# Mixture-of-experts layer behind a linear recurrence: tokens sorted through DRAM by scattering rows, units listed in four classes

**Profile.** The page is one execution under the profiler, slowest core; times in us unless marked ns, Lnnn a source line. Parts: engine busy times, 40 slices in busy tenths (PEclk is TensorE's granted clock), DMA queues, the critical chain, the costliest instruction groups (busy, mean ns, idle before and its releaser), DMA issues.

```text
span 206.2 us, 3425 instructions
## 1 busy us (share of the span) xinstructions
PE 156.8 (76%) x1077; PEld 130.7 (63%) x1077; DVE 127.9 (62%) x334; ACT 88.0 (43%) x271; POOL 130.7 (63%) x145
## 2 busy tenths in 40 slices
PE   7683987999928999898996997877687858898000
PEld 2241964665616988898995996776676747887000
DVE  6899959998497995967671555442473343410490
ACT  2793347243832340464653354443344424452510
POOL 5465835334970556877877877777777878772240
PEclk9999599999985999999999699999999999999855
DMA  4899300113000001111111111111111123212952
GB/s 134 232 389 409 143 0 14 41 51 102 2 0 3 0 2 29 51 49 43 51 38 54 51 52 52 41 38 51 51 51 38 43 46 51 51 54 89 312 172 64
DMA packets 16265, 16.20 MB, mean 79 GB/s; under 512 B 2076, under 2 KB 13852, under 8 KB 16252
## 3 DMA queue, kind: packets, MB, share of 16 engines
q1 hardware_dynamic: 13756, 10.92, 16.1%
q0 software_dynamic: 2496, 5.12, 9.4%
HBM read 11.38 MB, written 4.65 MB: 78 GB/s over the span
## 4 chain that ended last, share of the span: by engine, by line
PE 31%; DVE 24%; POOL 17%; DMA 10%; issue 8%; DVEq 4%; ACT 2%; SPq 1%
POOL y_rows L402 9%; POOL xg L394 8%; PE bank L1046 8%; PE bank L1059 7%; DMA xg<-xn_rows,tok_u 5%; DVEq L756 4%; PE bank L946 3%; PE bank L932 3%; DVE xs L822 3%; DVE xn L563 2%; DMA t<-y_rows 2%; DVE zs L631 2%; PE bank L1032 2%; PE bank L883 2%; DMA xs<-in_x 2%
## 5 line engine op out<-in xcount | busy, mean ns | idle before, releaser
L517 ACT ACTIVATE he<-bank,wring 128x128 f32<-128x128 f32 x156 | 44.7, 368 | 60.1 <-PE bank L1046 56.2
L394 POOL DMA_INDIRECT xg<-xn_rows,tok_u x39 | 44.5, 1142 | 15.0 <-issue 11.3
L402 POOL DMA_INDIRECT y_rows<-ys,dest_u x39 | 40.6, 1042 | 11.9 <-issue 10.1
L1046 PE MATMUL bank<-xgt,wring 128*128 128x128 f32 x312 | 43.3, 283 | 0.0
L1059 PE MATMUL bank<-wring,he 128*128 128x128 f32 x312 | 42.1, 279 | 0.4 <-DVE ys L750 0.4
L738 DVE COPY wring<-exw_s 128x1156 f32 x39 | 30.9, 793 | 13.7 <-issue 8.5
L1059 PEld LDWEIGHTS bank<-wring,he 128*128 128x128 f32 x312 | 38.7, 195 | 0.6 <-DVE ys L750 0.6
L1046 PEld LDWEIGHTS bank<-xgt,wring 128*128 128x128 f32 x312 | 38.7, 195 | 0.3 <-DVE xs L716 0.2
L750 DVE TENSOR_TENSOR ys<-bank,wring 128x128 f32<-128x128 f32 x39 | 11.4, 291 | 36.3 <-PE bank L1059 36.2
L1032 PE MATMUL bank<-ident,xg 128*128 128x128 f32 x39 | 12.1, 311 | 18.4 <-DMA xg<-xn_rows,tok_u 12.5
L1032 PEld LDWEIGHTS bank<-ident,xg 128*128 128x128 f32 x39 | 5.6, 143 | 23.1 <-issue 15.6
(11 more groups left out here) (169 smaller groups left out, 209.8 us busy)
## 6 DMA issues: line engine op xcount, KB each, us to landing
exw_s<-in_exw SPq DMA_DIRECT2D x1, 4112.0 KB, 16.4
t<-y_rows SPq DMA_DIRECT2D x8, 256.0 KB, 4.8
xs<-in_x SPq DMA_DIRECT2D x4, 256.0 KB, 3.6
xn_rows<-xn SPq DMA_DIRECT2D x4, 256.0 KB, 2.2
out_x<-xs SPq DMA_DIRECT2D x3, 256.0 KB, 2.2
xg<-xn_rows,tok_u POOLq DMA_INDIRECT x39, 2.9
y_rows<-ys,dest_u POOLq DMA_INDIRECT x39, 2.3
shw_s<-in_shw SPq DMA_DIRECT2D x1, 514.0 KB, 5.1
```

The lines of the kernel that those rows point to most:

```text
L394: pool.indirect_dma_start(xg[:, b, :], None, xn_dram, bass.IndirectOffsetOnAxis(tok_u[:, u:u + 1], 0)).then_inc(gathered[b], 16)
L402: pool.indirect_dma_start(y_dram, bass.IndirectOffsetOnAxis(dest_u[:, u:u + 1], 0), ys[:, b, :], None).then_inc(scattered[b], 16)
L517: act.activation(he[:, b, c, :], HU[b][c // 2][:, c % 2 * P:c % 2 * P + P], ACT.Silu, bias=wring[:, b, OB1 + c:OB1 + c + 1]).then_inc(h_ma ...
L1046: ins = pe.matmul(HU[b][c // 2][:, c % 2 * P:c % 2 * P + P], wring[:, b, c * P:c * P + P], xgt[:, b, :], start=True, stop=True)
```

**Starting point.**

| what | value |
| --- | --- |
| time, 3 executions | 205.69 to 207.1 us, median 206.78 us |
| span of the profiled execution | 206.2 us |
| busy: PE, DVE, ACT, POOL | 156.8, 127.9, 88.0, 130.7 us |
| PE, two layers of a unit (L1046, L1059) | 43.3 and 42.1 us |
| POOL, gathers (L394) and scatters (L402) | 44.5 and 40.6 us, 39 of each |
| ACT, a unit's four activations (L517) | 44.7 us, 368 ns each |
| DVE, copies of weights (L738), of transposed rows (L742), of results (L750) | 793, 281 and 291 ns each, 39 of each |
| chain that ended last, by engine | PE 31%, DVE 24%, POOL 17%, DMA 10%, issue 8% |

**Task.**

```python
# 1. linear recurrence, 64 complex states
xn = layernorm(x)
Bu = einsum('bti,ni->btn', xn, B_re + 1j * B_im) * gamma
s[t] = lam * s[t - 1] + Bu[t]                       # associative_scan over 1024 steps
x = x + (s @ C.T).real + xn @ D.T
# 2. mixture of experts, E = 8 experts, the K = 2 best, hidden size I = 512
xf = layernorm(x).reshape(-1, 128)
gates = softmax(relu(xf @ Wr1 + br1) @ Wr2 + br2)
tg, ti = top_k(gates, 2)
tg = softmax(tg / 2)
out = silu(xf @ Ws1 + bs1) @ Ws2 + bs2              # shared layers
for e in range(8):
    h = silu(xf @ We1[e] + be1[e]) @ We2[e] + be2[e]
    out = out + sum(tg * (ti == e), -1)[:, None] * h
x = x + out
```

**Patch.**

- Each group's 4 x 128 x 2 rows are scattered once, as they are routed, to `sorted_rows` in DRAM, at a position that is the expert's own region plus the row's rank in it. A row carries its first choice and its destination in two more columns. SyncE then copies a unit's 128 contiguous rows with an ordinary DMA.
- Units are listed in four classes by the group whose rows complete them, in three segments of 9, 8 and 22 units, so that units of complete rows can start before the later groups are placed; results of groups 0 to 2 are loaded, weighed and added between later units.
- The input matrix is applied once a group; ScalarE exchanges the halves.
- The shared layers' first layer is a plain float32 product for all groups (before, groups 1 to 3 were split into high and low parts in three products), and their pieces, of all groups, stand before the units, but for the second layer of the last group.
- The top two of the gates come from `max` and `max_index` per tile; the second normalization and the copy of a unit's transposed rows move from VectorE to ScalarE. Loops over units are written out.

```diff
-    xn_dram = nc.dram_tensor("xn_rows", [TOKENS, C], F32, kind="Internal").ap()
+    xs_dram = nc.dram_tensor("sorted_rows", [E * CAP + SPARE * P, ROW], F32, kind="Internal").ap()
+SEGMENTS = ((2, 9, 1), (3, 8, 2), (4, UNITS - 17, CLASSES))
+DONE = (24, 24, 31, 35)
+WEIGH_AT = (30, 32, 36)
+ADD_AT = (34, 35, 38)
 # sync
+            for s, (groups, n_units, _) in enumerate(SEGMENTS):
+                sp.wait_ge(tabled_units, 2 * (s + 1))
+                sp.load(row_regs[0:SEG_REGS[s]], row_i[0:1, SEG_AT[s]:SEG_AT[s] + SEG_REGS[s]])
...
+                for g in range(groups):
+                    sp.wait_ge(spread[g], 16 * GB)
+                for u in range(START_OF[s], START_OF[s] + n_units):
+                    if u >= AHEAD:
+                        sp.wait_ge(dest_made, u - AHEAD + 1)
+                    sp.dma_start(xg[:, u % AHEAD, :], xs_dram[bass.ds(rows[u - START_OF[s]], P), :]).then_inc(gathered[u % AHEAD], 16)
+                    if u == DONE[0] + AHEAD - 2:
+                        load_results(0)
+                        load_results(1)
+            load_results(2)
...
+            for n, (i, done) in enumerate(((TILES - TG, DONE[3]), (TILES - 2, UNITS))):
+                for b in range(RESULTS):
+                    sp.wait_ge(scattered[b], 16 * len(range(b, done, RESULTS)))
+                sp.dma_start(yt[:, i:i + 2, :, :], y_view[:, i:i + 2, :, :]).then_inc(ld_last[n], 16)
 # gpsimd
-            for u in range(UNITS + LAG):
-                if u < UNITS:
-                    gather(u)
-                if u >= LAG:
-                    scatter(u - LAG)
+            def spread_x(g, j):
+                if j == 0:
+                    pool.wait_ge(placed, 2 * (g + 1))
+                pool.indirect_dma_start(xs_dram, bass.IndirectOffsetOnAxis(pos_u[:, g, j:j + 1], 0),
+                                        xr[:, TG * g + j % TG, :], None).then_inc(spread[g], 16)
...
+            for j in range(GB):
+                spread_x(GROUPS - 1, j)
+            for u in range(UNITS):
+                scatter(u)
 # scalar
+            def swap_halves(g):
+                act.wait_ge(bu_done, g + 1)
+                act.copy(t2[0:NS, g, :], HB[g % 2][NS:P, :])
+                act.copy(t2[NS:P, g, :], HB[g % 2][0:NS, :]).then_inc(swapped, 1)
+            def take_x(u):
+                act.wait_ge(turned_x, u + 1)
+                act.copy(xgt[:, u % RING, :], TB[:, 0:P]).then_inc(xgt_made, 1)
 # vector, in this order
+            choose(0)
+            residual(2)
+            put(0)
+            residual(3)
+            choose(1)
+            put(1)
+            tally(0)
+            table(0)
+            offsets(first_regs, SEG_AT[0], SEGMENTS[0][1])
+            choose(2)
+            put(2)
+            tally(1)
+            choose(3)
+            put(3)
+            tally(2)
+            table(1)
...
+            set_weights(offs[0], 0)
+            set_weights(offs[1], 1)
+            weights_of_choice()
+            add_shared(0)
+            offsets(next_regs, SEG_AT[1], SEGMENTS[1][1])
+            list_classes(2)
+            list_rows(2)
+            mark_past(2)
+            add_shared(1)
...
+            add_shared(2)
+            take_x(0)
+            for u in range(UNITS):
+                if u + 1 < UNITS:
+                    take_x(u + 1)
+                if u:
+                    take_y(u - 1)
...
 # tensor
-            for j in range(BLOCKS):
-                ins = pe.matmul(LB[:, P:P + 2 * UNITS], in_row[:, j, :], from_who[:, j, :, :]...)
+            for g in (1, 2):
+                for i in range(TG):
+                    shared_1(IC * (g + 1) + i)
+                    shared_2(g, range(i, i + 1))
+            turn_x(0)
+            for u in range(UNITS):
+                if u + 1 < UNITS:
+                    turn_x(u + 1)
+                up(u)
+                if u:
+                    down(u - 1)
+            down(UNITS - 1)
+            shared_2(GROUPS - 1)
```

More of the change, by code:

```diff
@@ L40 @@
 TOKENS = TILES * P
-BLOCKS = K * TILES
 UNITS = K * TOKENS // P + E - 1
 RING = 3
[L44 to L48, removed]
+RESULTS = 8
+AHEAD = 8
+ROW = C + 2
+CAP = TOKENS + P
+SPARE = E - 1
+PADS = E + SPARE
 FINE = 32
@@ new lines, in seq_moe_kernel @@
+        counts = sb("counts", [P, 2, CLASSES, E])
+        caps = sb("caps", [P, LISTED + 1])
+        prev = sb("prev", [P, LISTED + 1])
+        fresh = sb("fresh", [P, LISTED + 1])
+        over = sb("over", [P, LISTED])
+        taken = sb("taken", [P, E])
+        units_to = sb("units_to", [P, LISTED + 1])
+        first_row = sb("first_row", [P, LISTED + 1])
+        row_step = sb("row_step", [P, LISTED])
+        past = sb("past", [P, max(SEG_REGS), LISTED])
+        stepped = sb("stepped", [P, max(SEG_REGS), LISTED])
@@ L192, in seq_moe_kernel @@
+        RT = bank[2]
+        CARRY = RT[:, GT - 1:GT]
+        LB = [RT[:, 0:TILES * E], RT[:, 0:TILES * E], RT[:, 0:TILES * E], bank[7][:, 0:TILES * E]]
         TB, YB = bank[3], bank[4]
+        RANK = [TB[:, g * GB * E:(g + 1) * GB * E] for g in range(GROUPS)]
+        COUNT = [TB[:, GROUPS * GB * E + s * 16:GROUPS * GB * E + s * 16 + E] for s in range(CLASSES)]
         YF = (bank[5], bank[7])
[L194 to L197, removed]
+        RH = bank[6]
@@ L271, in _, with load_results @@
-            for g in range(GROUPS - 1):
+            sp.wait_ge(pads_made, 3)
+            sp.dma_start(spare_view, pad_rows[:, E:, :]).then_inc(spare_stored, 16)
+            def load_results(g):
+                for b in range(RESULTS):
+                    sp.wait_ge(scattered[b], 16 * len(range(b, DONE[g], RESULTS)))
+                sp.dma_start(yt[:, tiles(g), :, :], y_view[:, tiles(g), :, :]).then_inc(ld_y[g], 16)
+            pad_regs = [sp.alloc_register(f"pad{e}") for e in range(E)]
+            row_regs = [sp.alloc_register(f"row{n}") for n in range(max(SEG_REGS))]
@@ new lines, in _ @@
+            for s, (groups, n_units, _) in enumerate(SEGMENTS):
+                sp.wait_ge(tabled_units, 2 * (s + 1))
+                sp.load(row_regs[0:SEG_REGS[s]], row_i[0:1, SEG_AT[s]:SEG_AT[s] + SEG_REGS[s]])
+                rows = [sp.snap(r, min_val=0, max_val=E * CAP + (SPARE - 1) * P) for r in row_regs[0:n_units]]
+                if s == len(SEGMENTS) - 1:
+                    sp.wait_ge(padded_at, 1)
+                    sp.load(pad_regs, pad_i[0:1, 0:E])
+                    for e in range(E):
+                        at = sp.snap(pad_regs[e], min_val=0, max_val=E * CAP - P)
+                        sp.dma_start(xs_dram[bass.ds(at, P), :], pad_rows[:, e, :]).then_inc(pads_stored, 16)
+                    sp.wait_ge(pads_stored, 16 * E)
+                    sp.wait_ge(spare_stored, 16)
+                for g in range(groups):
[7 more added lines that the diff above has]
+                        load_results(1)
@@ L276, in _ @@
+            sp.wait_ge(summed, 3)
+            sp.dma_start(out_view[:, tiles(2), :], acc[:, tiles(2), :]).then_inc(stored, 16)
+            for n, i in enumerate(range(TILES - TG, TILES, 2)):
+                sp.wait_ge(finished, n + 1)
                 sp.dma_start(out_view[:, i:i + 2, :], acc[:, i:i + 2, :]).then_inc(stored, 16)
             sp.wait_ge(stored, 16 * (GROUPS + 1))
-            sp.wait_ge(xn_stored, 16 * GROUPS)
         @block.gpsimd
@@ L465, in normalize, with normalize2 @@
                 ins.then_inc(xn1_made, 1)
+            def normalize2(g):
+                act.wait_ge(shift2_made, g + 1)
+                for i in range(TG * g, TG * g + TG):
+                    ins = act.activation(xr[:, i, 0:C], x1[:, i, :], ACT.Identity, bias=shift2[:, i:i + 1],
+                                         scale=rstd[:, 1, i:i + 1])
+                ins.then_inc(xn2_made, 1)
             sums(1)
@@ L710, in _, with choose @@
-            for j in range(DVE_ROWS):
-                v.tensor_scalar(in_row[:, j, :], row_iota[:], pr[:, j:j + 1], None, ALU.is_equal).then_inc(posed, 1)
+            def choose(g):
+                v.wait_ge(lg_done, g + 1)
+                for i in range(TG * g, TG * g + TG):
+                    ins = v.max(ranked[:, i, :], LB[g][:, i * E:i * E + E])
+                link(ins)
+                for i in range(TG * g, TG * g + TG):
+                    ins = v.max_index(index[:, i, :], ranked[:, i, :], LB[g][:, i * E:i * E + E])
+                link(ins)
+                if g == 0:
+                    v.wait_ge(cst, CONSTS)
+                wide = [P, K, TG, E]
+                for k in range(K):
+                    ins = v.tensor_tensor(chosen[:, g, k, :, :], expert_iota[:, None, :].broadcast_to([P, TG, E]),
+                                          index[:, tiles(g), k:k + 1].broadcast_to([P, TG, E]), ALU.is_equal)
+                ins.then_inc(routed, 1)
+                v.tensor_copy(xr[:, tiles(g), C], index[:, tiles(g), 0]).then_inc(placed, 1)
+                v.wait_ge(routed, g + 1)
```

(162 more changed lines are left out.)

713 lines of the change are left out of this document (296 added, 417 removed).

**Outcome.** Change in run time: -18.8%.

The changed kernel takes 167.97 us (median of 4, 167.26 to 168.37), the kernel before on the same chip 206.94 us: a ratio of 0.8117, 95% interval 0.808 to 0.8154.

A forecast was written before the change was run, and what follows sets the result against it. It took GpSimd to bound the old units and TensorE the new ones, at 2.2 us each. First unit at 86 us, 86 us of units and a 12 us end sum to 184 us, range 175 to 193 us.

The forecast's parts named there:

- GpSimd bounds the units: Units of the kernel before: GpSimd's gather and scatter, with issue behind each, need 2.80 us a unit; TensorE is not the limit.
- TensorE then needs 2.1 us a unit, say 2.2: Units after the change: TensorE bounds with two layers and a transpose, 2.10 us, taken as 2.2, 86 us for 39 units.
- ScalarE can take the copy of the transposed rows: Units after the change: ScalarE with that copy needs about 1.75 us a unit, VectorE less, so neither should bound.
- The front gets 3 us longer, by VectorE's small operations and GpSimd's scatters: Before the units: one-hot products go, small VectorE operations and 32 scatters come; first unit 3 us later, at 86 us.
- The other way that the prediction named: Front: VectorE's tables and two groups' scatters delay the first unit to 104 us, kernel 211 us; chance of slower 0.04.
- The end gets 12 us shorter: Behind the units: most loads, weighing, sums and part of the last shared group leave the 24.0 us tail, leaving 12 us.

**Why the prediction was wrong.**

The change was forecast as faster, from 207 to 184 us, by three terms: units 13 us shorter, the work behind them 12 us shorter, the front 3 us longer. It measured 168 us: units 23.5 us shorter (98.9 to 75.4 us), the end 13.0 us shorter (24.0 to 11.0 us), the front 3.1 us shorter (the first unit at 80.2 in place of 83.3 us). Against the forecast, the units were 10.6 us shorter (75.4 for 86 us), the first unit was 5.8 us earlier (80.2 for 86 us) and the end 1.0 us shorter (11.0 for 12 us).

The main cause of the gain is that GpSimd no longer issues the gathers. In the kernel before with the gathers alone moved to SyncE, as plain copies of fixed rows and so without the work of sorting, the time fell from 207.51 to 187.42 us, 20.1 of the 39 us. In the changed kernel with one more indirect gather a unit on GpSimd it rose to 206.65 us (one execution), and the units to 2.72 us each. That this is the old time is partly chance, as the units got 6.1 us longer than they had been. The second cause is that results are loaded and weighed among the units: with those of the first three groups again at the end, the changed kernel took 176.66 us, 8.7 us more.

**"GpSimd bounds the units."** Right. It issued a gather (1.150 us) and a scatter (1.048 us) a unit, with 0.30 us behind each. TensorE waited 12.5 us for gathered rows. Nine gathers ran ahead of the first scatter, where the prediction said twelve; its sum does not use that number. The Trainium skill, "DMA: Bandwidth & Descriptors", section "SWDGE vs HWDGE vs iDMA", says that for transfers issued by GpSimd its own cores compute the descriptors, while SyncE's come from dedicated hardware. The times of the traces agree with that: issuing one unit's copy held SyncE's queue 0.47 us in the changed kernel, and an indirect gather held GpSimd 1.150 us in the mean before.

**"TensorE then needs 2.1 us a unit, say 2.2."** Wrong: this is the step that failed most. The sum was 0.89 + 0.89 + 0.32 us, where the 0.32 was the whole length of one transpose. In a steady run the transpose overlaps its neighbours and adds 0.11 us. The units ran at 1.90 us each, and 39 of them took 75.4 us where 86 had been predicted (77.0 us to the end of the last one's second layer). The kernel before had both numbers in its own trace (start us, us):

```profile
147.05 1.06 PE L1046 MATMUL bank<-xgt,wring 128*128 128x128 f32 x8
148.84 0.27 PE L1032 MATMUL bank<-ident,xg 128*128 128x128 f32 x1
148.95 1.06 PE L1046 MATMUL bank<-xgt,wring 128*128 128x128 f32 x8
150.87 0.14 PEld L1032 LDWEIGHTS bank<-ident,xg 128*128 128x128 f32 x1 [0.16 <-issue]
150.88 0.33 PE L1032 MATMUL bank<-ident,xg 128*128 128x128 f32 x1
151.04 1.09 PE L1046 MATMUL bank<-xgt,wring 128*128 128x128 f32 x8
```

The first layers at 147.05 and 148.95 us, which nobody kept waiting, are 1.90 us apart, and the transpose between them starts 0.11 us ahead of the second. The next distance is 2.09 us. There the transpose's weight load came after a pause of 0.16 us, for which the profile shows no cause, the transpose stood by itself, and it is the one that the prediction took its 0.32 us from. What the prediction added for waiting was hardly needed: TensorE was busy 73.98 of 75.40 us.

**"ScalarE can take the copy of the transposed rows."** Right, but it was booked as harmless and is a gain. With that copy back on VectorE the changed kernel took 172.73 us, 4.8 us more: 3.0 us in the units and 1.8 us ahead of the first. VectorE also loads registers with the experts' offsets, and a copy behind such a load arrives late. In the kernel before two loads of twelve inside its loop took 2.96 and 2.78 us. With these loads in fours (1.00 to 1.12 us each), in the kernel before with plain gathers, the time went from 187.42 to 184.07 us only, and some 2.4 us of that were in the units. In the changed kernel, whose loops are written out, a load of four took 0.34 us. Neither the loads nor the copy stood in the sum, though 5.7 us of waits for that copy were in the trace of before.

**"The front gets 3 us longer, by VectorE's small operations and GpSimd's scatters."** Wrong in sign. From 48.5 us to the first unit TensorE was busy 29.56 of 31.70 us: its own products bound the front, and VectorE's tables ran beside them. With four products of the last shared group and their activations put back behind the units, the first unit started at 77.2 in place of 80.0 us. The other way that the prediction named, a first unit delayed to 104 us by VectorE's tables and the scatters, did not come either.

How large the gain of the front is, is less sure than its sign. TensorE's busy time up to the first unit fell from 38.79 + 29.21 = 68.0 us to 35.70 + 29.56 = 65.3 us. The second product of the input matrix and the one-hot products are gone, and the last shared group's first layer is new there. But the granted clock rose too, from 0.93 and 0.90 in the two windows of the front to 0.96 and 1.00. Two executions with the changed kernel's front, that with the extra gathers and that with the results at the end, up to their first unit:

```profile
0.00:78.60 78.60, 63.61 (x373) 41.41 (x374) 64.99 (x260) 46.65 (x124) 53.71 (x86) 1.00 0.37 119
0.00:80.30 80.30, 67.08 (x373) 43.99 (x374) 65.36 (x260) 46.77 (x124) 53.33 (x85) 0.94 0.35 117
```

The same products are 3.5 us of busy time and 1.7 us of start apart, at clocks of 1.00 and 0.94. In three profiled executions of either front, that of the kernel before started the first unit between 81.6 and 83.2 us, that of the changed kernel between 78.6 and 80.3 us. So the gain is somewhere from 1.3 to 4.6 us, and how much of it the clock gave was not separated.

**"The end gets 12 us shorter."** Right within 1 us. Most of it are the results of the first groups: put back, the time behind the last unit's second layer went from 9.5 to 18.9 us. Plain gathers alone, in the kernel before, took 3.9 us off the end (23.0 to 19.1 us); 2.2 us of that are scatters that no longer stood in line. The last shared group's first layer, which the prediction named too, made the end 4.0 us longer when put back behind the units (9.5 to 13.5 us). While the results are still at the end it shows no effect: 18.9 us without it in the changed kernel, 19.1 us with it in the kernel before with plain gathers.

What the runs leave open: with plain gathers and small loads the kernel before spent 81.5 us in the units, the changed one 77.0. The copy on ScalarE accounts for 3.0 us. The last 1.5 us was not tried by itself; the loops written out, with their shorter register loads, are a candidate. The start of units before the last groups' rows are placed was not tried by itself either. Nor were the float32 products of the shared layers and the top-two operations: they show only in the sums of the front.

**What to carry to other kernels.**

Price an engine's pace from two neighbouring units that nobody kept waiting, start to start, and not from a sum of pieces of the chain; a piece that stands by itself, right behind a pause, shows time that otherwise overlaps. When the engine that issues indirect transfers bounds a loop, scatter once into sorted order and read each block back with plain copies from another queue. Then look at who is busy up to the loop: a front in which TensorE is busy nearly all the time (here 29.56 of 31.70 us) pays for TensorE's work, not for the small operations beside it.

**What the runs showed of the hardware.**

- VectorE's register loads delay its next copy, and their count alone does not give their time. Inside a loop, at an address that the loop counts, twelve took 2.96 and 2.78 us and four (in the kernel before with loads in fours) 1.00 to 1.12 us, with some 0.4 us of "issue" before the copy that follows. Outside a loop, in the same kernel before, fourteen took 1.56 us, and in the changed kernel, at fixed addresses, twelve took 1.10, eight 0.64 and four 0.34 us.
- A scatter holds GpSimd much less than it takes to land: 1.256 us mean against 2.9 us median. The Trainium skill, "Perfetto Trace Analysis", section "DMA Instruction — SWDGE (GPSIMD)", says that the profiled end of such an instruction is the end of descriptor generation and not of the movement; the two numbers agree with that.
- The same scatter held GpSimd 1.048 us in the kernel before and 1.076 us with the extra gathers, but 1.267 us in the changed kernel's units. The trace of the changed kernel shows what goes with the long ones:

```profile
109.23 0.76 DVE L908 COPY wring<-exw_s 128x1156 f32 x1
109.38 1.45 POOL L425 DMA_INDIRECT y_rows<-zs,dest_u  x1 [0.45 <-DVE zs L921]
111.27 0.98 POOL L425 DMA_INDIRECT y_rows<-zs,dest_u  x1 [0.45 <-DVE zs L921]
111.37 0.76 DVE L908 COPY wring<-exw_s 128x1156 f32 x1 [0.37 <-DVE zs L921]
```

A scatter that begins 0.15 us behind VectorE's copy of the next weights takes 1.45 us, one that begins 0.10 us ahead of it 0.98 us. That the copy is the cause was not tried.
